# Products of chunks 8 to 14 kept on chip, with the first sample's last chunk read apart, in a spectral block

### What is the reference?

```python
def _L0_conv_ref(x, ...):
    y = _ln_ch(x, ln1_g, ln1_b)
    xf = _sht(y)                                   # rfft over longitude, Legendre over latitude
    w = w_spec_r + 1j * w_spec_i                   # (128, 128, 32, 32), 69 MB used
    yf = jnp.einsum('bihw,oihw->bohw', xf[:, :, :MH, :MW], w)
    yf = jnp.pad(yf, ((0, 0), (0, 0), (0, LMAX - MH), (0, MMAX - MW)))
    y = _isht(yf)
    y = _gelu(y + _conv1x1(x, skip_w, skip_b))
    z = _ln_ch(y, ln2_g, ln2_b)
    z = _conv1x1(_gelu(_conv1x1(z, fc1_w, fc1_b)), fc2_w, fc2_b)
    return _gelu(y + z)

x = x + _L0_conv_ref(_gn(x), ...)
```

### Which lines change?

Products 8 to 14 are copied from PSUM into a tile laid over the spectra that have been used up (`kept`), and only the first sample's two rows of each are stored at once. All sixteen rows of them are stored behind product 15, and the products of the second sample are read after those stores. The turn of the first sample's spectrum no longer waits for chunk 15: chunk 15 is dumped to the other scratch and its rows are written over the turned tile by reads of their own, three in all. The first piece of chunk 3's weights is issued earlier and the rest in pieces; the four pieces of chunk 15 end with one of 5 terms instead of 9. Warming matmuls change in number.

```diff
+KEPT = CHUNKS // 2 - 1
 PIECES = ((0, 8), (8, 16), (16, 24), (24, TERMS))
+LAST_PIECES = ((0, 8), (8, 20), (20, 28), (28, TERMS))
...
+        spectra = sb("x_spec", CHUNKS * 2 * B * TERMS)
+        x_spec = spectra.ap().rearrange("p (j r s t) -> p j r s t", j=CHUNKS, r=2, s=B)
+        kept = spectra[:, 0:KEPT * 9 * C].rearrange("p (j k) -> p j k", j=KEPT)
...
+        def last_chunk_rows(k0, k1):
+            per = LAT // 2 // TURNS
+            return (z_t[CHUNKS - 1:128:CHUNKS, per * k0 * C:per * k1 * C].rearrange("p (n o) -> p n o", o=C),
+                    scratch[1].rearrange("(n a j o) -> a n j o", a=8, j=CHUNKS, o=C)
+                    [:, per * k0:per * k1, CHUNKS - 1, :])
+        def product_tile(j):
+            return kept[:, j - CHUNKS // 2, :] if CHUNKS // 2 <= j < CHUNKS - 1 else ys[j % 2]
+        def first_rows(j, q):
+            t0, t1 = QUARTERS[q]
+            return (spec_y[0:2 * B:B, j, t0:t1, :].rearrange("p t o -> p (t o)"),
+                    product_tile(j)[32 * q:32 * q + 16:B, 0:(t1 - t0) * C])
+        def kept_rows(q):
+            t0, t1 = QUARTERS[q]
+            return (spec_y[:, CHUNKS // 2:CHUNKS - 1, t0:t1, :].rearrange("p j t o -> p j (t o)"),
+                    kept[32 * q:32 * q + 16, :, 0:(t1 - t0) * C])
...
 (SyncE)
             park_waves(PAIRS, 0, 2, (0,))
+            sp.wait_ge(s_leg, 2 * B - 3)
+            load_piece(3, 3, 0)
...
             sp.wait_ge(s_leg, 2 * B - 2)
-            load_weights(3, 3)
+            for k in range(1, 4):
+                load_piece(3, 3, k)
...
-            for k, (t0, t1) in enumerate(PIECES):
+            for k, (t0, t1) in enumerate(LAST_PIECES):
...
-            for e in range(2):
-                sp.wait_ge(s_yo[e], 64 * (CHUNKS // 2 - e))
-            for r in range(2):
-                dst, src = product_rows(0, r, CHUNKS - SLOTS, CHUNKS - 1)
-                sp.dma_start(dst, src).then_inc(s_yt1, 16)
             sp.wait_ge(s_ya, CHUNKS)
             sp.wait_ge(s_yd, CHUNKS)
             for q in (2, 3):
+                dst, src = first_rows(CHUNKS - 1, q)
+                sp.dma_start(dst, src).then_inc(s_yk[2], 16)
+            park_chunks(CHUNKS - SLOTS, CHUNKS - 1, s_zd3, 1, s_zo)
+            sp.wait_ge(s_zo, 32 * SLICES)
+            turn_spectrum(0, 0)
+            load_pixels(0, 1)
+            turn_spectrum(1, 0)
+            sp.wait_ge(s_yt0, 32)
+            sp.wait_ge(s_yt2, 32)
+            sp.wait_ge(s_yt1, 32)
+            for q in range(4):
+                dst, src = kept_rows(q)
+                sp.dma_start(dst, src).then_inc(s_rest, 16)
+            sp.wait_ge(s_yt, 32)
+            for q in range(4):
                 dst, src = chunk_rows(CHUNKS - 1, q)
-                sp.dma_start(dst, src).then_inc(s_yo[1], 16)
-            park_chunks(CHUNKS - SLOTS, CHUNKS - 1, s_zd3, 1, s_zo3)
-            sp.wait_ge(s_yo[1], 64 * CHUNKS // 2)
-            dst, src = product_rows(0, 0, CHUNKS - 1, CHUNKS)
-            sp.dma_start(dst, src).then_inc(s_yt, 16)
-            load_pixels(0, 1)
-            park_chunks(CHUNKS - 1, CHUNKS, s_zd, SLICES, s_zo)
-            sp.wait_ge(s_zo3, 32)
-            sp.wait_ge(s_zo, 32 * SLICES)
-            for k in range(TURNS):
-                turn_spectrum(k, 0)
-                if k == 0:
-                    load_products(1)
+                sp.dma_start(dst, src).then_inc(s_rest, 16)
+            sp.wait_ge(s_zo3, 16)
+            sp.wait_ge(s_zx[1], 16)
+            dst, src = last_chunk_rows(1, 2)
+            sp.dma_start(dst, src).then_inc(s_zn[1], 16)
+            turn_spectrum(2, 0)
+            sp.wait_ge(s_rest, 128)
+            load_products(1)
             load_pixels(0, 2)
+            turn_spectrum(3, 0)
             load_pixels(0, 3)
+            sp.wait_ge(s_zx[2], 16)
+            sp.wait_ge(s_zx[3], 16)
+            dst, src = last_chunk_rows(2, 4)
+            sp.dma_start(dst, src).then_inc(s_zn[2], 16)
+            for k in range(3):
+                sp.wait_ge(s_zn[k], 16)
...
 (TensorE)
                 if first and i == 0:
-                    stay_warm(2, 5)
+                    stay_warm(2, 4)
                 if i % 2 == 0:
                     pe.wait_ge(s_zx[i // 2], 16 * b + 16)
+                    if first:
+                        pe.wait_ge(s_zn[min(i // 2, 2)], 16)
...
             product(CHUNKS - 1, 1, SLOTS - 1, CHUNKS // SLOTS, False, MODES)
+            stay_warm(2, 1)
             pe.wait_ge(s_zd, SLICES - 1)
             pe.wait_ge(s_yt1, 32)
             inverse_chunks(CHUNKS - SLOTS, CHUNKS - 1, 6).then_inc(s_il3, 1)
-            stay_warm(2, 5)
+            stay_warm(2, 2)
...
 (ScalarE; VectorE's copy_product likewise)
-                if j > 1:
+                if 1 < j < CHUNKS // 2:
                     act.wait_ge(s_yo[e], 64 * (j // 2))
+                elif j == CHUNKS - 1:
+                    act.wait_ge(s_yo[e], 64 * (CHUNKS // 4))
+                elif j > 1:
+                    act.wait_ge(s_cx, j + 2)
...
                 for q in quarters:
-                    dst, src = chunk_rows(j, q)
-                    nc.scalar.dma_start(dst, src).then_inc(s_yo[j % 2], 16)
+                    if j < CHUNKS // 2:
+                        dst, src = chunk_rows(j, q)
+                        nc.scalar.dma_start(dst, src).then_inc(s_yo[j % 2], 16)
+                    else:
+                        dst, src = first_rows(j, q)
+                        nc.scalar.dma_start(dst, src).then_inc(s_yk[j // SLOTS - 2 + (j == CHUNKS - 1)], 16)
...
+                if j == CHUNKS - 2:
+                    act.wait_ge(s_yk[1], 64 * (SLOTS - 1))
+                    load_products(0, CHUNKS - SLOTS, CHUNKS - 1, s_yt1)
-            act.wait_ge(s_yo[1], 64 * CHUNKS // 2)
-            dst, src = product_rows(0, 1, CHUNKS - 1, CHUNKS)
-            nc.scalar.dma_start(dst, src).then_inc(s_yt, 16)
+            act.wait_ge(s_yk[2], 64)
+            load_products(0, CHUNKS - 1, CHUNKS, s_yt)
+            act.wait_ge(s_zd, SLICES)
+            nc.scalar.dma_start(scratch[1].rearrange("(p r j o) -> p r j o", p=128, r=2, o=C)[:, :, CHUNKS - 1, :],
+                                z_lat.rearrange("p (r j) o -> p r j o", r=2)[:, :, CHUNKS - 1, :]).then_inc(s_zo3, 16)
+            act.wait_ge(s_zo3, 16)
+            act.wait_ge(s_zx[0], 16)
+            dst, src = last_chunk_rows(0, 1)
+            nc.scalar.dma_start(dst, src).then_inc(s_zn[0], 16)
```

More of the change, by code:

```diff
@@ L63, in build @@
         extra = sb("extra", 2 * COMP * C // 2 + CHUNKS * TERMS)
-        x_spec = sb("x_spec", CHUNKS * 2 * B * TERMS).ap()\
-            .rearrange("p (j r s t) -> p j r s t", j=CHUNKS, r=2, s=B)
+        spectra = sb("x_spec", CHUNKS * 2 * B * TERMS)
+        x_spec = spectra.ap().rearrange("p (j r s t) -> p j r s t", j=CHUNKS, r=2, s=B)
+        kept = spectra[:, 0:KEPT * 9 * C].rearrange("p (j k) -> p j k", j=KEPT)
         wt = [arena[:, s * WEIGHTS:(s + 1) * WEIGHTS].rearrange("p (t r o) -> p t r o", t=TERMS, r=2)
@@ L203, in build @@
         s_wp = [sem(f"s_wp{k}") for k in range(4)]
+        s_yk = [sem(f"s_yk{k}") for k in range(3)]
+        s_rest = sem("s_rest")
         s_ya = sem("s_ya")
@@ L224, in build @@
         s_zx = [sem(f"s_zx{k}") for k in range(TURNS)]
+        s_zn = [sem(f"s_zn{k}") for k in range(3)]
         s_y = sem("s_y")
@@ L284, in wave_rows @@
                      s_fo[k // 2 % 2]) for r2 in range(2)]
+        def last_chunk_rows(k0, k1):
[3 more added lines that the diff above has]
+                    [:, per * k0:per * k1, CHUNKS - 1, :])
         def product_rows(b, r, j0, j1):
             return yt[64 * r:64 * r + TERMS, j0:j1, :], spec_y[b + B * r, j0:j1, :, :].rearrange("j t o -> t j o")
+        def product_tile(j):
+            return kept[:, j - CHUNKS // 2, :] if CHUNKS // 2 <= j < CHUNKS - 1 else ys[j % 2]
         def chunk_rows(j, q):
             t0, t1 = QUARTERS[q]
-            return spec_y[:, j, t0:t1, :].rearrange("p t o -> p (t o)"), ys[j % 2][32 * q:32 * q + 16, 0:(t1 - t0) * C]
+            return spec_y[:, j, t0:t1, :].rearrange("p t o -> p (t o)"), product_tile(j)[32 * q:32 * q + 16, 0:(t1 - t0) * C]
+        def first_rows(j, q):
[6 more added lines that the diff above has]
+                    kept[32 * q:32 * q + 16, :, 0:(t1 - t0) * C])
         block = ctx.enter_context(nc.Block())
@@ L691, in product @@
                 for blk in range((TERMS + 3) // 4):
-                    if last and blk in (0, 2, 4, 6):
-                        pe.wait_ge(s_wp[blk // 2], 16)
+                    for k, (t0, _) in enumerate(LAST_PIECES):
+                        if last and 4 * blk == t0:
+                            pe.wait_ge(s_wp[k], 16)
                     for r in range(2):
@@ L973, in copy_product @@
                 act.wait_ge(s_mix, j + 1)
-                if j > 1:
+                if 1 < j < CHUNKS // 2:
                     act.wait_ge(s_yo[e], 64 * (j // 2))
```

(26 more changed lines are left out.)

### Where does the old version spend its time?

How to read it: one execution, slowest core, us unless ns; L and a number is a source line. 1 busy time by engine, 2 the same in 40 slices (tenths; PEclk the granted TensorE clock), 3 DMA queues, 4 the chain that set the end, 5 groups by cost and what they waited for, 6 DMA issues and landing times.

```text
span 884.5 us, 19981 instructions
## 1 busy us (share of the span) xinstructions
PE 774.6 (88%) x7794; PEld 535.7 (61%) x7794; DVE 549.7 (62%) x1752; ACT 390.4 (44%) x586; POOL 428.7 (48%) x422
## 2 busy tenths in 40 slices
PE   0788999999998966667699999999999999999995
PEld 0577778887885845556355555655556565565552
DVE  5997898888502322222137777767777676777666
ACT  0454555545620100000026556565655655665664
POOL 0786778777810000000015556555655655655765
PEclk9977999989956988888699999999999999999999
DMA  9798998989799999999695587686776777675542
GB/s 347 274 326 295 315 296 281 297 291 312 251 323 418 378 417 420 408 416 406 222 262 176 195 293 233 225 286 214 261 252 227 239 265 244 230 267 198 202 168 119
DMA packets 126735, 248.76 MB, mean 281 GB/s; under 512 B 8370, under 2 KB 83762, under 8 KB 114610
## 3 DMA queue, kind: packets, MB, share of 16 engines
q1 hardware_dynamic: 122946, 242.48, 77.5%
q10 hardware_dynamic: 3696, 5.01, 1.6%
HBM read 176.03 MB, written 71.43 MB: 280 GB/s over the span
## 4 chain that ended last, share of the span: by engine, by line
PE 25%; POOL 25%; issue 17%; DVE 15%; DMA 15%; ACT 2%; SPq 0%; ACTq 0%; POOLq 0%; DVEq 0%
POOL arena L554 14%; DMA arena<-in_w_spec 11%; POOL l_r L546 10%; DVE ln_st L1133 6%; DVE gn_st L1086 6%; PE ps L619 5%; PE ps L603 4%; PE ps L699 3%; PE ps L585 3%; PE ps L796 2%; PE ps L805 1%; DMA arena<-in_x 1%; PE ps L667 1%; PE ps L831 1%; PE ps L854 1%
## 5 line engine op out<-in xcount | busy, mean ns | idle before, releaser
L546 POOL TENSOR_TENSOR l_r<-l_w,minus_half 128x8 f32<-128x8 f32 x64 | 105.4, 1647 | 373.8 <-DVE l_w L1125 373.8
L554 POOL TENSOR_TENSOR arena<-arena 128x1024 f32<-128x1024 f32 x63 | 149.5, 2373 | 3.2 <-ACT arena L1030 3.1
L1008 ACT ACTIVATE arena<-ps,gn_cur 128x1024 f32<-128x1024 f32 x64 | 71.3, 1115 | 145.6 <-PE ps L805 145.6
L1238 DVE TENSOR_TENSOR arena<-ps,arena 128x1024 f32<-128x1024 f32 x64 | 78.4, 1225 | 90.0 <-PE ps L854 89.7
L796 PE MATMUL ps<-arena,skip_s 128*128 128x512 f32 x256 | 121.2, 596 | 5.0 <-issue 3.8
L1133 DVE BATCH_NORM_STATS2 ln_st<-ps 128x6 f32<-128x128 f32 x512 | 108.0, 282 | 26.1 <-PE ps L585 26.1
L699 PE MATMUL ps<-arena,extra 128*16 128x128 f32 x2048 | 83.0, 322 | 39.4 <-DMA arena<-in_w_spec 36.0
L1253 DVE BATCH_NORM_STATS2 l_st<-ps 128x6 f32<-128x128 f32 x512 | 107.1, 283 | 0.0
L913 ACT ACTIVATE extra<-ps 128x512 f32<-128x512 f32 x128 | 76.3, 596 | 69.5 <-DVE ln_st L1133 68.8
L699 PEld LDWEIGHTS ps<-arena,extra 128*16 128x16 f32 x2048 | 69.2, 114 | 53.2 <-DMA arena<-in_w_spec 38.9
L585 PE MATMUL ps<-c_ident,arena 128*128 128x128 f32 x512 | 79.6, 306 | 22.4 <-POOL arena L493 22.0
(11 more groups left out here) (80 smaller groups left out, 1089.2 us busy)
## 6 DMA issues: line engine op xcount, KB each, us to landing
arena<-in_x SPq DMA_DIRECT2D x63, 1024.0 KB, 6.2
arena<-in_w_spec SPq DMA_DIRECT2D x11, 4224.0 KB
out_dram<-arena SPq DMA_DIRECT2D x63, 512.0 KB, 3.4
arena<-spec_x SPq DMA_DIRECT2D x32, 512.0 KB, 7.1
spec_x<-arena SPq DMA_DIRECT2D x126, 128.0 KB, 3.4
spec_x<-arena SPq DMA_DIRECT2D x62, 256.0 KB, 2.7
arena<-in_w_spec SPq DMA_DIRECT2D x15, 1024.0 KB, 22.0
arena<-spec_x SPq DMA_DIRECT2D x8, 1024.0 KB
```

Of the source, the lines that this page charges most:

```text
L546: nc.gpsimd.tensor_tensor(l2_r[i % 2][:, :], l2_w[i % 2][:, 3, :], minus_half[:, :], ALU.pow)\
L554: nc.gpsimd.tensor_tensor(ob[i % 2], r2[i % 2], xb[:, k * STEP:(k + 1) * STEP], ALU.add)\
L1238: nc.vector.tensor_tensor(rr[i % 2], banks(6 if last and n < B * STEPS - 1 else 2, 2), g[i % 4], ALU.add).then_inc(s_r, 1)
```

### How fast was the old version?

| | |
|---|---|
| time, median of 3 | 884.68 us (884.14 to 885.09) |
| profiled execution: its own time | 886.34 us |
| profiled execution: span | 884.5 us |
| mean granted TensorE clock | 0.923 |
| PE busy | 774.6 us (88%) |
| DVE busy | 549.7 us (62%) |
| ACT busy | 390.4 us (44%) |
| POOL busy | 428.7 us (48%) |
| DMA | 248.76 MB, mean 281 GB/s |

### What did the forecast say?

The prediction took the weight stream to bound the kernel where the change acts. It summed 4.5 us gained, 0.5 more from shorter pieces and 1 lost to 4 us, forecasting 880.7 us, range 876.5 to 884.5.

### What happened to the run time?

The kernel now needs 1.5% more time.

The changed kernel took 898.63 us (median of 4 runs, 895.77 to 900.02) against 884.69 us before: ratio 1.0154, 95% interval 1.0124 to 1.0183. It is slower by 13.9 us. Its profiled execution took 895.77 us, with a span of 893.9.

A forecast was written before the change was run, and what follows sets the result against it.

The forecast's parts named there:

- The weight stream bounds the middle stage: Up to product 15's copy: 1.66 MB less at 413 GB/s saves 4.0 us; product 15 ends about 4.5 us sooner.
- The first inverse transforms start 14 to 15 us after that copy: Behind product 15's copy: shorter warming and the spectrum turned ahead of chunk 15 save about 5.5 us of 20.3.
- Sample 1's products can be taken 25 to 26 us after the copy: One step after the first transforms: the products' read waits for 2.16 MB of stores, so nothing of that gain stays.
- TensorE's clock costs about 1 us: At TensorE's wait behind product 15: its clock may drop, so 1 us of full-speed matmuls would take 2.
- What is gained or lost up to there reaches the end: After sample 1's products: later steps, each behind the last, carry the net 4 us to the end.
- The strongest way to the other side: At sample 1's products: their read lands 6 us later than estimated and the clock falls for two steps, giving 887 us.
- The hole before product 0: At 260 to 265 us, DMA share 0.42: the early piece of chunk 3 fills part of it, counted as 0.5 us.

### Why was the prediction wrong?

The main cause of the 13.9 us: the products that the change keeps on chip are stored behind product 15 from 16 adjacent partitions per transfer, and such a store moved only 108 to 114 GB/s, at a DMA share of 0.96 to 0.98. While these 1.9 MB drain, the 32 KB read that the first inverse transforms wait for needs 17.5 us (2.3 us when the stores were held back behind it), and TensorE idles 18.7 us for it. With the stores put back into the weight stream, and all else of the change left, the kernel took 886.4 us instead of 898.6; with the same stores read from every eighth partition, at 203 GB/s, it took 890.6, and the small read still needed 8.6 us.

The Trainium skill, page "SBUF — State Buffer", section "Door 1: The DMA port swizzle", says that a DMA's rate depends on how many of 16 SBUF ports its partitions reach, and lists 104 GB/s for partitions 0 to 15 and 189 to 196 for sets that reach 8 ports. By its map the 16 adjacent partitions of such a store reach 4 ports and every eighth partition 8. This case's runs agree: 108 to 114 GB/s and 203.

Point by point:

- *The weight stream bounds the middle stage, and 1.66 MB less in it is worth about 4.5 us.* Right in kind, sized too high. From the start of product 0 to the copy of product 15 the profiles have 151.9 us before, 151.8 with the stores put back, and 148.9, 149.9 and 148.2 in the three kernels without them there: 2.0 to 3.7 us.
- *The first inverse transforms start 14 to 15 us after that copy, not 20.3.* This is the step that failed: they started 35.2 us after it. The prediction saw the stores in the queue, but counted them against sample 1's products alone; the last chunk's small read waited for them too. Even with the stores put back it was 20.6 us: the early turns and pixels stand ahead of the last chunk's dump, which took 6.2 us where its second half took 1.64 before, and that ate what the shorter warming gave (that they cause it is read from the order of issue, not shown).
- *Sample 1's products can be taken 25 to 26 us after the copy, when 2.16 MB of stores have landed.* They were taken after 43.2 us. These stores do gate that read, and TensorE's program order can make it count: with the stores held back behind the last chunk's read TensorE idled 21.1 us until the products had landed. In the changed kernel it did not wait for them at all; the last chunk's read had held it longer. The size of the stores was wrong too, as the prediction puts no low rate on them: at 108 to 114 GB/s the kept 1.9 MB alone need about 17 us (1.9 MB at 0.11 MB per us).
- *TensorE's clock costs about 1 us.* It cost 2.7 from the first transforms to sample 1's products (8.0 us for 5.3, at a granted clock of 0.52), after nearly 19 us without a matmul; the four skip matmuls took 3.78 us for 1.99.
- *What is gained or lost up to there reaches the end.* Right: from sample 1's products to the end four of the five profiled kernels take 432.9 to 433.5 us, and the one with the longest wait before them 436.3.
- *The strongest way to the other side was sample 1's read landing 6 us late, for 887 us.* The clock fell as it says, but the read that came late was another, the last chunk's, and the products were taken 17 us later than estimated. A late read of the products themselves held TensorE only when the stores were held back, and that kernel took 909.0 us.

The hole before product 0, which the earlier piece of chunk 3 was to fill, is smaller (DMA share from 260 to 265 us 0.70 to 0.98 in the four kernels that have that piece, for 0.42), but no run parts the worth of the piece from the forward stage's own spread, 5 us among these four.

### What carries over to other kernels?

Price a store that no other transfers overlap by where its rows sit in SBUF, not by the bandwidth that a neighbouring full-width load reaches: look in the trace for a high DMA share beside a low rate. Moving traffic off a saturated stream helps only if the place it goes to has no small, latency-bound transfer behind it; count what is queued ahead of each transfer that the next stage waits for, on every queue. A kept result should be laid out for its later store as well as for its copy, across partitions; no kernel here keeps the products so.

### What did the runs show that was not expected?

- The 32 KB read was issued on ScalarE's queue, the stores on SyncE's; still it took 17.5 us beside stores at 114 GB/s, 8.6 us beside stores at 203 GB/s, and 2.3 us without them. A queue of its own did not let it pass.
- Slow stores do not look idle: the share stays at 0.96 to 0.98, as at 404 to 413 GB/s in the weight stream, where it is 1.03.
- Within the weight stream such 16-partition stores, between loads, cost 2.0 to 3.7 us in all for 1.66 MB; behind it nearly the same bytes (1.9 MB) held the read that the kernel waited for 17.5 us.
